# Row moments of both layer norms moved to ScalarE, and both ends of a state-space and feed-forward kernel rebuilt

### What is the reference?

```python
xz = x @ in_proj_w; xi, z = split(xz)                  # 256 -> 2 x 512
xi = silu(causal_conv4(xi) + conv_b)                   # over time, by channel
dt, Bm, Cm = split(xi @ x_proj_w)                      # 16, 16, 16
dt = softplus(dt @ dt_proj_w + dt_proj_b)
h[t] = exp(dt[t] * A) * h[t-1] + dt[t] * xi[t] * Bm[t] # 512 channels x 16 states
y[t] = sum_over_states(h[t] * Cm[t]) + xi[t] * D
new = (y * silu(z)) @ out_proj_w
fg = sigmoid(x @ fg_w + fg_b)
x = layernorm(x + fg * x + (1 - fg) * new)             # (x - mean) / sqrt(var + 1e-5)
x = layernorm(x + (silu(x @ Wg.T) * (x @ Wu.T)) @ Wd.T) # hidden 768, int weights / 127
```

### What does the change do?

- Both layer norms of the first seven sequences take the row mean and the sum of squares from ScalarE: per 128 rows one Identity pass (scale -1/256) and one Square pass (bias: minus the mean), each with an accumulated sum over the row, in place of VectorE's bn_stats and bn_aggr. The last sequence keeps bn_stats.
- POOL_UNITS has 23 units in place of 27, and all slot tables are new.
- Start: the first input weight comes in two halves, small constants by ScalarE's queue, the first four rows of B and of C as single loads with semaphores of their own; the exponential of A_log moves ahead; 12 matmuls on zeros run before the first projection; the convolution of channel block 0 of sequence 0 goes to TensorE, as in the later sequences; 9 taps stay on VectorE there in place of 12.
- End: for the last sequence three quarters of the output projection are issued in slots 58 to 62 of its scan, the two gate matmuls at slots 38 and 48, and a separate function does the rest: norms by halves, three banks in rotation in the hidden layer, two stores.

```diff
-    2, 3, 6, 7, 8, 10, 12, 15, 16, 17, 18, 19, 28, 29, 30, 32,
-    34, 35, 37, 43, 44, 48, 50, 52, 55, 56, 59,
+    0, 3, 6, 9, 10, 13, 15, 18, 19, 20, 22, 27, 30, 33, 35, 41,
+    44, 47, 48, 49, 50, 57, 59,
...
+FIRST = (1, 2, 3, 0)
+WARM = 12
...
+        def tanh_of(b):
+            spare = XT[:, (b + 1) % 2, :, :].rearrange("p k t -> p (k t)").rearrange("p (t d) -> p t d", d=DM)
+            return spare if b == BATCH - 1 else TanhF
+
+        def xi_copy_of(b, index):
+            return Skip[:, :] if first(b) else Ht[:, 4 + index % 2, :]
...
-                    (Win[:, :, 0:DI], in_w[:, 0:DI].rearrange("(k p) n -> p k n", p=P)),
-                    (ConvW[:, :, :], conv_w.rearrange("(k p) o t -> p k (o t)", p=P)),
-                    (ConvB[:, :], conv_b),
+                    (Win[:, :, 0:DI // 2], in_w[:, 0:DI // 2].rearrange("(k p) n -> p k n", p=P)),
+                ],
+                w_in_rest: [
+                    (Win[:, :, DI // 2:DI], in_w[:, DI // 2:DI].rearrange("(k p) n -> p k n", p=P)),
...
-                    (NegA[:, :, :], a_log.rearrange("(k p) n -> p k n", p=P)),
...
+            def load_first():
+                for n in range(CHUNK):
+                    for dst, row, loaded in ((Bc, n, B_first[n]), (Cc, NS + n, C_first[n])):
+                        sp.dma_start(dst[:, n, :], bc_rows[row:row + 1, :].partition_broadcast(P)
+                                     ).then_inc(loaded, 16)
+
             def load_bc(b):
                 sp.wait_ge(bc_stored, level(b, 16, 16))
-                for c in range(NS // CHUNK):
+                if first(b):
+                    load_first()
+                for c in range(1 if first(b) else 0, NS // CHUNK):
...
-                if has_post(b):
+                if b == BATCH:
+                    target = rows(out, b - 1, SEQ).rearrange("(t p) d -> p t d", p=P)
+                    for half in (0, 1):
+                        blocks = slice(2 * half, 2 * half + 2)
+                        sp.wait_ge(out_ready, b + half)
+                        sp.dma_start(target[:, blocks, :], X1[:, (b - 1) % 2, blocks, :]).then_inc(stored, 16)
+                elif has_post(b):
...
-                for k in range(NK):
-                    reach(pe, u_ready, b, NK, k + 1)
+                for i, k in enumerate(FIRST if first(b) else range(NK)):
+                    reach(pe, u_ready, b, NK, i + 1)
                     mm = nc.tensor.matmul(bank[0:X_ROWS, :], Wxp[:, k, :], U[:, b % 2, k, :],
-                                          start=(k == 0), stop=(k == NK - 1))
+                                          start=(i == 0), stop=(i == NK - 1))
...
+            def out_proj_begin(b, t):
+                if t == 0:
+                    reach(pe, gt_copied, b, NK, NK - 1)
+                    pe.wait_ge(xn_loaded, level(b, 16, 16))
+                if t % 2 == 0:
+                    take(BANK["nf"][t // 2], mixed, b, 2, t // 2 + 1)
+                rows = W[BANK["nf"][t // 2]][:, (t % 2) * DM:(t % 2 + 1) * DM]
+                nc.tensor.matmul(rows, Id[:, :], X1[:, b % 2, t, :], start=(t % 2 == 0), stop=False, skip_group_check=True)
+                for c in range(NK - 1):
+                    nc.tensor.matmul(rows, Gt[:, c, t * P:(t + 1) * P], Wout[:, c, :], start=False, stop=False,
+                                     skip_group_check=True)
+
+            def out_proj_end(b, t):
+                c = NK - 1
+                rows = W[BANK["nf"][t // 2]][:, (t % 2) * DM:(t % 2 + 1) * DM]
+                mm = nc.tensor.matmul(rows, Gt[:, c, t * P:(t + 1) * P], Wout[:, c, :], start=False, stop=(t % 2 == 1),
+                                      skip_group_check=True)
+                if t % 2:
+                    mm.then_inc(nf_done, 1)
...
+            def finish(b):
+                g_transpose(b, NK - 1)
+                reach(pe, gt_copied, b, NK, NK)
+                for t in range(TB):
+                    out_proj_end(b, t)
+                for half in (0, 1):
+                    bank = take(BANK["x1t"][half], x1t_copied, b, 2, half + 1)
+                    reach(pe, x1_ready, b, 1, 1 + half)
+                    for c in range(KM):
+                        for t in (0, 1):
+                            mm = nc.tensor.transpose(bank[:, (2 * c + t) * P:(2 * c + t + 1) * P],
+                                                     X1[:, b % 2, 2 * half + t, c * P:(c + 1) * P], Id[:, :])
+                    mm.then_inc(x1t_done, 1)
+                for c in range(NC):
+                    hidden(b, c, ffn_bank(b, "gate", c), Wgate, gate_done, silu_g)
+                    hidden(b, c, ffn_bank(b, "up", c), Wup, up_done, hid_ready)
+                for t in range(TB):
+                    down(b, t)
...
+                    if b == BATCH - 1:
+                        for t in steps(PE_AT, "last", s):
+                            out_proj_begin(b, t)
...
+            pe.wait_ge(warm_ready, 1)
+            for _ in range(WARM):
+                nc.tensor.matmul(Y[:, :], Warm[:, 0:P], Warm[:, :], start=True, stop=True)
             pe.wait_ge(w_in, 16 * LOADS["w_in"])
             for j in range(NK):
+                if j == NK // 2:
+                    pe.wait_ge(w_in_rest, 16 * LOADS["w_in_rest"])
                 xi(b, j)
+            for j in CONV_PE:
+                conv(b, j)
...
+            def moments(b, half, source, NegMean, mean, Squares, squares):
+                reach(act, source, b, 2, half + 1)
+                if half == 1:
+                    reach(act, squares, b, TB, 2)
+                elif squares is squares1:
+                    reach(act, squares2, b, TB, 0)
+                else:
+                    reach(act, squares1, b, TB, TB)
+                for t in (2 * half, 2 * half + 1):
+                    nc.scalar.activation(Spare[:, t % 2, :], X1[:, b % 2, t, :], ACT.Identity, scale=-1.0 / DM,
+                                         accum_out=NegMean[:, t:t + 1]).then_inc(mean, 1)
+                for t in (2 * half, 2 * half + 1):
+                    reach(act, mean, b, TB, t + 1)
+                    nc.scalar.activation(Spare[:, t % 2, :], X1[:, b % 2, t, :], ACT.Square, bias=NegMean[:, t:t + 1],
+                                         accum_out=Squares[:, t:t + 1]).then_inc(squares, 1)
...
+            act.wait_ge(w_const, 16 * LOADS["w_const"])
+            nc.scalar.activation(NegA[:, :, :], NegA[:, :, :], ACT.Exp).then_inc(a_exp, 1)
...
-                first_conv(j)
-            for j in range(NK):
-                first_silu(j)
-            act.wait_ge(w_scan, 16 * LOADS["w_scan"])
-            nc.scalar.activation(NegA[:, :, :], NegA[:, :, :], ACT.Exp).then_inc(a_exp, 1)
+                if j in CONV_PE:
+                    xi_copy(b, j)
+                else:
+                    conv_begin(b, j)
+            for j in FIRST:
+                conv_silu(b, j)
+            skip(b, 0)
+            nc.scalar.activation(Shift1[:, :], Eps[:, 0, :], ACT.Softplus)
...
-                statistics(b, half, mixed, Stats1, stats1)
-
-            def variance(b, mv, Mv, eps, Rs, var):
-                reach(dve, mv, b, TB, TB)
-                nc.vector.tensor_scalar(Rs[:, :], Mv[:, :, 1], eps, None, ALU.add).then_inc(var, 1)
-
-            def row_shift(b, Mv, Rs, rs, Shift, shift):
+                if b == BATCH - 1:
+                    statistics(b, half, mixed, Stats1, stats1)
+
+            def spread_of(b, squares, Squares, eps, Rs, var):
+                reach(dve, squares, b, TB, TB)
+                nc.vector.tensor_scalar(Rs[:, :], Squares[:, :], 1.0 / DM, eps, ALU.mult, ALU.add).then_inc(var, 1)
+
+            def shift_of(b, NegMean, Rs, rs, Shift, shift):
                 reach(dve, rs, b, 1, 1)
-                nc.vector.scalar_tensor_tensor(Shift[:, :], Mv[:, :, 0], -1.0, Rs[:, :],
+                nc.vector.tensor_tensor(Shift[:, :], NegMean[:, :], Rs[:, :], ALU.mult).then_inc(shift, 1)
...
+            def finish(b):
+                rows = (slice(0, 2), slice(2, 4))
+                last_product(b)
+                gated(b, NK - 1)
+                for half in (0, 1):
+                    mix_term(b, half)
+                    mix(b, half)
+                    dve.wait_ge(stats1, 2 * half + 2)
+                    aggregate(Stats1, Mv1, mv1, half)
+                    variance(b, mv1, Mv1, 4 * EPS, Rs1, var1, half, rows[half])
+                for half in (0, 1):
+                    row_shift(b, Mv1, Rs1, rs1, Shift1, shift1, half, rows[half])
+                for c in range(NC):
+                    gate_silu(b, c)
+                    gate_up(b, c)
+                for half in (0, 1):
+                    residual(b, half)
+                    dve.wait_ge(stats2, 2 * half + 2)
+                    aggregate(Stats2, Mv2, mv2, half)
+                    variance(b, mv2, Mv2, EPS, Rs2, var2, half, rows[half])
+                    row_shift(b, Mv2, Rs2, rs2, Shift2, shift2, half, rows[half])
...
```

(115 more changed lines are left out.)

128 lines of the change are left out of this document (76 added, 52 removed), and 3 rows, old and new, of the table PE_AT.

### Where does the old version spend its time?

The page is one execution under the profiler, slowest core; times in us unless marked ns, Lnnn a source line. Parts: engine busy times, 40 slices in busy tenths (PEclk is TensorE's granted clock), DMA queues, the critical chain, the costliest instruction groups (busy, mean ns, idle before and its releaser), DMA issues.

```text
span 1076.8 us, 13513 instructions
## 1 busy us (share of the span) xinstructions
PE 909.0 (84%) x4424; PEld 641.4 (60%) x4424; DVE 990.1 (92%) x1271; ACT 641.0 (60%) x948; POOL 955.1 (89%) x780
## 2 busy tenths in 40 slices
PE   5667779799879988799879989799879997798876
PEld 2335556547656576557656576557656586657734
DVE  4899989999999999999999999999999999999522
ACT  4556556846767665856767565956667664654221
POOL 0899999999999999999999999999999999999200
PEclk9766779899989999899999999899998998799889
DMA  6700171004600153003600153003600062000000
GB/s 211 327 1 1 42 259 54 1 1 159 215 1 1 42 216 117 1 1 140 223 12 1 42 194 138 1 1 132 242 0 1 33 244 79 1 1 1 20 0 20
DMA packets 25557, 85.53 MB, mean 79 GB/s; under 512 B 4088, under 2 KB 13950, under 8 KB 17295
## 3 DMA queue, kind: packets, MB, share of 16 engines
q1 hardware_dynamic: 25198, 84.60, 21.3%
q10 hardware_dynamic: 288, 0.07, 0.0%
HBM read 79.94 MB, written 4.72 MB: 79 GB/s over the span
## 4 chain that ended last, share of the span: by engine, by line
POOL 69%; issue 14%; DVE 8%; PE 6%; DMA 1%; ACT 1%; POOLq 0%; SPq 0%; DVEq 0%; ACTq 0%
POOL DBu L731 45%; POOL Prod L739 20%; POOL DtU L717 3%; DVE Prod L795 2%; PE Y L442 2%; DVE dA L795 2%; DVE Prod L804 1%; DVE U L783 1%; POOL Rs L722 1%; PE workC L482 1%; PE workC L462 1%; DVE Ht L857 1%; PE workA L411 0%; DVE FgS L930 0%; PE workB L492 0%
## 5 line engine op out<-in xcount | busy, mean ns | idle before, releaser
L731 POOL TENSOR_TENSOR DBu<-DtU,Bc 128x512 f32<-128x512 f32 x512 | 642.1, 1282 | 3.1 <-DMA Bc<-bc_rows 3.1
L609 ACT ACTIVATE dA<-Dt,NegA 128x512 f32<-128x512 f32 x512 | 337.3, 683 | 220.9 <-DVE Prod L804 217.4
L795 DVE TENSOR_TENSOR_SCAN dA<-dA,DBu 128x512 f32<-128x512 f32 x296 | 358.8, 1218 | 13.1 <-POOL DBu L731 12.6
L442 PE MATMUL Y<-Id,Prod 128*128 128x128 f32 x2048 | 295.0, 294 | 55.2 <-DVE Prod L804 32.7
L442 PEld LDWEIGHTS Y<-Id,Prod 128*128 128x128 f32 x2048 | 254.5, 152 | 125.8 <-DVE Prod L804 48.4
L739 POOL TENSOR_TENSOR Prod<-Prod,Cc 128x512 f32<-128x512 f32 x216 | 278.3, 1288 | 15.1 <-DVE Prod L795 15.0
L795 DVE TENSOR_TENSOR_SCAN Prod<-dA,DBu 128x512 f32<-128x512 f32 x216 | 260.9, 1212 | 3.8 <-ACT dA L609 2.8
L804 DVE TENSOR_TENSOR Prod<-dA,Cc 128x512 f32<-128x512 f32 x296 | 197.8, 669 | 0.0
L482 PE MATMUL workA<-Gt,Wgate 128*128 128x512 f32 x160 | 78.6, 615 | 0.8 <-ACT Gt L648 0.8
L722 POOL TENSOR_TENSOR Rs<-Rs,MinusHalf 128x4 f32<-128x4 f32 x16 | 16.1, 1007 | 69.8 <-DVE Rs L839 69.0
L482 PE MATMUL workB<-Gt,Wup 128*128 128x512 f32 x160 | 76.7, 603 | 0.0
(11 more groups left out here) (106 smaller groups left out, 1177.0 us busy)
## 6 DMA issues: line engine op xcount, KB each, us to landing
Bc<-bc_rows SPq DMA_DIRECT2D x32, 1024.0 KB, 6.8
Cc<-bc_rows SPq DMA_DIRECT2D x32, 1024.0 KB, 6.0
XT<-in_xT SPq DMA_DIRECT2D x8, 512.0 KB, 3.6
X<-in_x SPq DMA_DIRECT2D x8, 512.0 KB, 4.0
out_dram<-X SPq DMA_DIRECT2D x8, 512.0 KB, 9.4
Win<-in_in_w SPq DMA_DIRECT2D x2, 512.0 KB, 5.1
Ht<-in_gate_wT SPq DMA_DIRECT2D x1, 768.0 KB, 7.7
Ht<-in_up_wT SPq DMA_DIRECT2D x1, 768.0 KB, 9.2
```

The source lines that it names most:

```text
L442: mm = nc.tensor.matmul(Y[:, t * P:(t + 1) * P], Prod[:, slot, t * P:(t + 1) * P], Id[:, :], start=False, stop=(n == NS - 1), is_transpose ...
L609: nc.scalar.activation(dA[unit % DA_RING][:, :], Dt[:, k, :], ACT.Exp, scale=NegA[:, k, n:n + 1]).then_inc(dA_ready, 1)
L731: nc.gpsimd.tensor_tensor(DBu[:, unit % DBU_RING, :], DtU[:, k % 2, :], Bc[:, n, :], ALU.mult).then_inc(dBu_ready, 1)
L795: nc.vector.tensor_tensor_scan(h, bank, DBu[:, unit % DBU_RING, :], 0.0, ALU.mult, ALU.add).then_inc(h_ready, 1)
```

### How long did it take before?

| what | value |
|---|---|
| median of 3 runs | 1074.81 us (1074.24 to 1076.05) |
| the profiled execution: its time, its span | 1078.59 us, 1076.8 us |
| VectorE (DVE) busy | 990.1 us, 92% |
| GpSimd (POOL) busy | 955.1 us, 89% |
| TensorE (PE) busy, mean granted clock | 909.0 us, 84%; 0.916 of full speed |
| ScalarE (ACT) busy | 641.0 us, 60% |
| first dt u B of batch 0 starts | 30.18 us |
| last product with C (chain of waits) | 1007.26 to 1007.86 us |
| VectorE's waits for dt u B, whole run | 12.6 us |
| bn_aggr, 64 in the run | 7.2 us |

### Did it help?

Run time went down by 1.1%.

The changed kernel takes 1065.47 us (1064.89 to 1066.33, four runs), the kernel before 1075.43 us beside it; the ratio on record is 0.9887, 95% interval 0.9868 to 0.9906 (the quotient of these two medians is 0.9907). It is faster by 10 us by the medians, about a third of the 28 us forecast, and by 12 us by the ratio; its time lies above the range.

What follows compares the result with a forecast made beforehand. VectorE was taken to bound the middle, GpSimd just behind. From 1074.8 us, 10 us over seven batches, 8 at the start and 10 at the end came off: about 1047 us, range 1036 to 1062.

Steps and rivals of the forecast that it cites:

- VectorE sets the pace in the middle: Middle batches: VectorE busy 124.41 of 125 us, GpSimd 122.52, ScalarE 82.71; work taken from VectorE counts, work on ScalarE should not.
- The strongest way to the slower side: Middle: ScalarE's sixteen passes delay exponentials, ring runs dry twice a batch, VectorE waits 5 us each; about 1117 us; slower 0.05.
- a pass priced at 0.59 us: Middle batches: each of sixteen accumulating passes a batch on ScalarE, ahead of the exponentials, takes near 0.59 us.
- VectorE's work falls by 1.2 us a batch: Middle: statistics leave VectorE (3.0 and 0.9 us), four products come (2.7 us); net 1.2 us less a batch.
- 12.6 us of waits for GpSimd: VectorE's waits for GpSimd in the whole run, which should mostly go; 0.3 us a batch counted.
- a row of a quarter of the bytes (2 us less): Start: the 4.74 us load of B becomes a row of a quarter of the bytes, 2 us less.
- 1.5 us, hoisted: Start: a table load and an exponential between the last Silu and the copy, 1.5 us, move ahead.
- the bias's load: Start: the wait for the last small weight, the bias, ends at 7.2 us; another queue saves 1 to 2 us.
- the projection: End: output projection takes 9.4 us on the chain; three quarters of it moves ahead, 7 us.
- The give-back: End: TensorE is busy 24.2 of 27 us where the early projection goes, so 3 us come back.
- The halves at the last norm and store: End: normalizing and storing by halves saves about 1.2 us at each norm and 1 us of the store.
- The third bank in the hidden layer about 3 us: End, last sequence's hidden layer: a third bank saves about 3 us.

### Why was the prediction right in sign and wrong in size?

The kernel got faster by 10 us (1075.43 to 1065.47), and the main cause of the net gain is the rebuilt end: from the last gate multiplication to the end it took 66.9 us before and 53.4 after, while the last gate itself starts at 1009.9 us in both traces. With the output projection put back behind that gate, and nothing else undone, the kernel took 1071.77 us. In the middle, five batches took 609.8 us and then 612.2. The row moments on ScalarE relieved VectorE there of 18.8 us, by the run with them put back. The products moved to it added 12.9 (19 of them in this stretch). Its idle time grew by 8.3 us, and that undid the rest.

The forecast was 1047 us with a range of 1036 to 1062. Two losses inside the change that it did not see make up the missing 18 us: with the second norm's shift one slot later and the first rows of B and C in one piece, the kernel took 1047.68 us. That this is the forecast's own number is partly luck. Against the kernel before, that trace is 2.7 us shorter up to the first gate (8 forecast), 14.1 between the first and the last gate (10 forecast) and 13.5 behind it (10 forecast): the terms were off both ways and cancelled.

- That VectorE sets the pace in the middle and that work given to ScalarE is free held. With the moments put back on VectorE alone, everything else as changed, the kernel took 1093.01 us, 3.8 us more a batch, and VectorE's waits for ScalarE stayed (5.1 against 5.8 us in five batches). The strongest way to the slower side that was named, ScalarE's passes starving the four-bank ring, did not happen; a pass priced at 0.59 us took 0.42 or 0.49 us from start to start.
- That VectorE's work falls by 1.2 us a batch held: 605.54 to 599.70 us in five batches is 1.17. The step that failed is from there to 10 us of time. It took for granted that the other waits do not grow, and counted on 12.6 us of waits for GpSimd going away; the middle batches had none of them, 8.1 of the 12.6 us lay ahead of the very first scan, and 4.5 in batch 0. VectorE's waits over the whole run of the kernel before (us in total, times, longest):

```profile
DVE dA L795 <- POOL DBu L731: 12.6, 7, 8.1
```

  What happened in its place: VectorE's idle time in those five batches rose from 4.3 to 12.5 us, and they got 2.4 us longer. The new slot tables were in the diff, with variance and shift of the second norm both at slot 60 and GpSimd's root between them. That stall alone is 1.12 us, and the shift behind it takes 1.22 us in place of 0.71. With that one number changed to 61 the kernel took 1052.02 us, 13.5 less, more than the direct stall and the longer operation (1.6 x 7 = 11 us), because VectorE's waits for dA fell with it from 5.8 to 0.8 us in five batches. How the one leads to the other was not isolated.
- At the start 8 us were forecast, and the first gate came 1.9 us later. Two steps failed. The larger is "a row of a quarter of the bytes (2 us less)": it priced the first load and not the ones behind it. Single rows of B and C, interleaved, let one unit start each 2.1 us and held the fifth until 37.9 us; with one piece each the kernel took 1060.66 us, 4.8 less, and the first gate came at 76.6 us, 3 us ahead of the kernel before. The other is the table load and the exponential between the last Silu and the copy, "1.5 us, hoisted": they went, but a skip product, another table load and a tiny Softplus took their place, and the stretch takes 2.25 us where it took 1.57. What held are the taps (9.0 us, then 6.8). The first tap starts 0.8 us earlier (11.23 us, before 12.03) for the 1 to 2 us forecast of the bias's load: the last small constant on the other queue, behind four others, landed at 8.25 us, where the bias had landed at 7.17. Together the first dt u starts at 23.87 us, before at 25.83.
- At the end 10 us were forecast net of 3 us given back, and 13.5 came behind the gate. The term mis-sized is the projection: three quarters of 9.4 us, 7 us, were to go. With the residual's matmuls among them 11.5 us passed, of which 2.0 remain, 9.5 less. The first eight matmuls had run at 469 ns each where later ones took 216. From 1012.6 to 1016.1 us the granted clock was 0.50 of full speed, the lower of its two levels of 1.2 and 2.4 GHz, after TensorE had been busy 2.62 of the 5 us before 1010. After the change TensorE is busy 4.87 of these 5 us, and the clock is 1.00 while the rest of the projection runs. The give-back is smaller than 3 us: with the projection late, the last scan was 1.9 us shorter. The halves at the last norm and store gave 2.1 us, as forecast (from the last residual to the end 8.7 us, then 6.6); at the first norm they gave 0.5 us and not 1.2 (from the last matmul of the projection to the first transpose 6.34 us, then 5.87).
- "The third bank in the hidden layer about 3 us" was wrong, so the end came near its forecast by two errors of opposite sign. From the first hidden matmul to the first down matmul it was 24.24 us and is 23.28, and 0.86 of that is one group of four matmuls at a higher clock (0.67 of full speed, then 1.00). TensorE had not been waiting for a bank: at full clock a group of four follows the last every 1.72 us in both kernels.
- The four products moved to VectorE, 2.7 us a batch by the forecast, did cost VectorE that much work, but taking them back does not help. With GpSimd given its 27 products again in the changed kernel, it took 1087.45 us; how much of that is GpSimd's load and how much slots made for 23 products stays open.

Not run alone, and so open: the twelve matmuls on zeros, the earlier gate matmuls, the norms by halves and the third bank, for which only the traces above speak, and the rest of the new slot tables.

### What carries over to other kernels?

When two engines take turns within a fixed order, a saving on the busiest one is worth only what its own order lets through: for every operation of it, look how far ahead its input was asked for, and do not ask another engine and use the answer in the same slot. Split a load to start earlier only after pricing the whole series, up to the point where the consumer runs without waits. When an operation is moved off the critical path, look at what now stands in its place. At the end of a kernel, matmuls that can be issued before the last dependency are worth most, because they leave a stretch in which nothing else runs.

### What did the runs show that was not expected?

- The shift, a VectorE operation on 128x4 elements, lasts from 0.15 us to 1.22 us (14 of them: 13.8 us in all after the change, 7.8 us with the slot moved). GpSimd's timeline of the kernel after, beside a shift that starts at 392.24 us and lasts 1.22 us:

```profile
391.20 1.01 POOL L845 TENSOR_TENSOR Rs<-Rs,MinusHalf 128x4 f32<-128x4 f32 x1 [0.96 <-DVE Rs L967]
392.18 1.27 POOL L862 TENSOR_TENSOR DBu<-DtU,Bc 128x512 f32<-128x512 f32 x1
```

  The shift ends at 393.46 and GpSimd's multiplication at 393.45. In the Trainium skill, "SBUF — State Buffer", section "SBUF: two separate sides", a VectorE operation with two SBUF inputs and a GpSimd operation that reads SBUF exclude each other for a whole instruction, and so do a VectorE operation in a mode that uses two ports and a GpSimd operation; the trace agrees for the shift, whose two inputs both lie in SBUF. The scans and products, with one input in PSUM, stay at 1.22 and 0.67 us whatever GpSimd does. At the end of the kernel before, where GpSimd has nothing to do behind its root, the shift that waits for it takes 0.16 us. So waiting for GpSimd's root in the scan costs twice: GpSimd, once free, takes its next 1.27 us multiplication just before the shift can start.
- In quarter-microsecond slices, 98 to 188 GB/s moved from 25.0 to 27.5 us with the single-row loads; with four-row loads in their place the slices of that stretch had 295 to 492. The Trainium skill, same page, section "The DMA setup-cost knee", gives about 224 GB/s for a 256 KiB transfer and 341 for 1 MiB; the direction agrees, the numbers here are of several transfers in flight.
- An accumulating pass over 128x256 on ScalarE takes 0.41 us (Identity) or 0.49 us (Square), and the accumulator's reading is an instruction of its own, 0.19 us in the record, of which about 0.1 us is added before the next one starts.
